# Linear attention with a spiking gate on eight cores: another order of loads, gate groups and output projections

## The diff under test

SyncE's queue issues x chunks 0 and 2 only; chunks 1 and 3 are issued first on ScalarE's queue, ahead of the small constants `cr` and `cf`. The store of the first transposed stripe (`xstore(0)`) moves behind the loads of x 4 to 11, and x 8 to 11 wait for the second half of wg. wg is issued after the statistics of chunks 4 and 5. On TensorE the first halves of the second stripe's q groups run before the gate groups of the first stripe, which are split in two pairs; ScalarE's and VectorE's orders follow, and the banks are dealt out by a table. The first `scores` waits for three gates, and the second stripe's q is waited for behind it. In the second phase `wom(2)` to `wom(7)` come behind their `pjs`, and so do the last two.

```diff
+    GORDER = ([(0, kind, i) for kind in "qkv" for i in range(4)]
+              + [(0, "g", 0), (0, "g", 1)] + [(1, "q", i) for i in range(4)]
+              + [(0, "g", 2), (0, "g", 3)]
...
+    GBANK0 = (0, 1, 2, 4, 5, 6, 7, 0, 1, 2, 4, 5, 6, 4, 0, 1, 2, 7, 5, 6)
...
 (TensorE)
-        for i in range(4):
-            if i % 2 == 0:
-                e.wait_ge(d_wt["wg"][i // 2], 16)
+        xt(4)
+        e.wait_ge(v_xr, 5)
+        xt(5)
+        e.wait_ge(v_xr, 6)
+        for j in range(4):
+            bank_free(gnum(1, "q", j))
+            qkg(1, "q", j, 0, 2 * CH)
+        e.wait_ge(d_wt["wg"][0], 16)
+        for i in range(2):
             bank_free(gnum(0, "g", i))
             qkg(0, "g", i)
-            if i == 0:
-                xt(4)
-            elif i == 1:
-                e.wait_ge(v_xr, 5)
-                xt(5)
-                e.wait_ge(v_xr, 6)
-                for j in range(4):
-                    bank_free(gnum(1, "q", j))
-                    qkg(1, "q", j, 0, 2 * CH)
         xt(6)
         e.wait_ge(v_xr, 7)
         xt(7)
         e.wait_ge(v_xr, 8)
         for j in range(4):
             qkg(1, "q", j, 2 * CH, SW)
+        e.wait_ge(d_wt["wg"][1], 16)
+        for i in range(2, 4):
+            bank_free(gnum(0, "g", i))
+            qkg(0, "g", i)
...
                 else:
-                    e.wait_ge(a_v, 4)
+                    e.wait_ge(a_th, 3)
+                scores(ca)
+                if ca == 0:
+                    e.wait_ge(a_th, 4)
                     e.wait_ge(v_qf, 8)
-                    e.wait_ge(a_th, 2)
-                scores(ca)
...
-                elif n > 1:
+                for n in range(2, 8):
+                    pjs(n)
+                    wom(n)
+            else:
+                for n in range(8 * s, min(8 * s + 8, NB - 2)):
                     wom(n)
                     pjs(n)
+        for n in (NB - 2, NB - 1):
+            pjs(n)
+        for n in (NB - 2, NB - 1):
+            wom(n)
...
 (ScalarE)
+        e.dma_start(out=XB[1][:], in_=x_d[1]).then_inc(d_xb[1], 16)
+        e.dma_start(out=XB[3][:], in_=x_d[3]).then_inc(d_xb[3], 16)
         e.dma_start(out=cr[:], in_=cr_d).then_inc(d_cr, 16)
...
+        xnorm0(4)
         vcopy(0, 2)
...
-        xnorm0(4)
+        for c in range(5, 8):
+            xnorm0(c)
         gate(0, 0)
-        xnorm0(5)
         gate(0, 1)
-        xnorm0(6)
-        gate(0, 2)
-        xnorm0(7)
-        gate(0, 3)
+        if NCH > 8:
+            lnsum(8)
+            lnsq(8)
         for i in range(4):
             phi(1, "q", i)
-            if i == 0 and NCH > 8:
-                lnsum(8)
-            if i == 2 and NCH > 8:
-                lnsq(8)
+        gate(0, 2)
+        gate(0, 3)
...
 (VectorE)
         bn(4)
         bn(5)
+        bn(6)
         xrcopy(4)
         xrcopy(5)
+        bn(7)
...
+                if n < NB - 2:
+                    ot(n)
         for k in range(5):
             count(NB - 1, k)
+        ot(NB - 2)
         gg(NB - 1)
         ot(NB - 1)
...
 (GpSimd)
+        for i in range(2):
+            wload(wv, wv_d, i * 2048, (i + 1) * 2048, d_wt["wv"][i])
+        scale_bias(4)
+        scale_bias(5)
+        for i in range(2):
+            wload(wg, wg_d, i * 2048, (i + 1) * 2048, d_wt["wg"][i])
+        scale_bias(6)
+        scale_bias(7)
...
 (SyncE)
-        for c in range(4):
+        for c in (0, 2):
             xload(c)
-        xstore(0)
         e.wait_ge(d_wt["wv"][1], 16)
         for c in range(4, 8):
             xload(c)
+        e.wait_ge(d_wt["wg"][1], 16)
         for c in range(8, min(12, NCH)):
             xload(c)
+        xstore(0)
         xstore(1)
```

More of the change, by code:

```diff
@@ L182, in build_program @@
     NE = 20
-    GORDER = ([(0, kind, i) for kind in KINDS for i in range(4)]
-              + [(1, "q", i) for i in range(4)]
+    GORDER = ([(0, kind, i) for kind in "qkv" for i in range(4)]
+              + [(0, "g", 0), (0, "g", 1)] + [(1, "q", i) for i in range(4)]
+              + [(0, "g", 2), (0, "g", 3)]
               + [(1, kind, i) for i in range(4) for kind in "kvg"]
               + [(s, kind, i) for s in range(2, NS) for i in range(4) for kind in KINDS])
+    GBANK0 = (0, 1, 2, 4, 5, 6, 7, 0, 1, 2, 4, 5, 6, 4, 0, 1, 2, 7, 5, 6)
     GNUM = {key: n for n, key in enumerate(GORDER)}
@@ L195, in gbank @@
     def gbank(g):
-        return (0, 1, 2, 4, 5, 6, 7)[g % 7] if g < NE else (g - NE) % 3
+        return GBANK0[g] if g < NE else (g - NE) % 3
     def gprev(g):
@@ L488, in pe_program @@
                     fcs(f)
[L489 to L497, removed]
-                elif n > 1:
+            if s == 0:
+                wom(0)
+                wom(1)
+                pjs(0, 0, 28)
+                pjs(1, 0, 28)
+                pjs(0, 28)
+                pjs(1, 28)
+                for n in range(2, 8):
[3 more added lines that the diff above has]
+                for n in range(8 * s, min(8 * s + 8, NB - 2)):
                     wom(n)
                     pjs(n)
+        for n in (NB - 2, NB - 1):
+            pjs(n)
+        for n in (NB - 2, NB - 1):
+            wom(n)
     def act_program(e):
@@ L792, in dve_program @@
                         ).then_inc(v_su, 1)
-        bn(6)
-        bn(7)
         xrcopy(6)
@@ L843, in dve_program @@
                 gg(n)
-                ot(n)
+                if n < NB - 2:
+                    ot(n)
         for k in range(5):
             count(NB - 1, k)
+        ot(NB - 2)
         gg(NB - 1)
@@ L912, in pool_program @@
         scale_bias(0)
+        scale_bias(1)
         for i in range(2, 4):
             wload(wq, wq_d, i * D, (i + 1) * D, d_wq[i])
-        scale_bias(1)
         for i in range(2):
```

## The computation

```python
xn = layernorm(x)
q, k = phi(xn @ W_Q.T), phi(xn @ W_K.T)        # phi(u) = elu(u) + 1; 8 heads of 64
v    = xn @ W_V.T
S = g * S + k v^T ;  z = g * z + k             # token after token
y = (S q) / (z . q + eps) * sigmoid(xn @ W_g.T + b)
s = y @ W_O.T                                  # 512 -> 1024
h = relu(xn @ W_fc.T) ** 2                     # 1024 -> 4096
u = h @ W_proj.T                               # 4096 -> 1024
spikes = mean over 5 steps of (0.9 * mem + u - reset > 1)   # equals counting thresholds that u passes
out = x + s * silu(spikes)
```

## Baseline

| what | value |
|---|---|
| time, median of 3 | 1278.67 us |
| profiled execution | 1278.07 us |
| its span, slowest core | 1276.5 us |
| TensorE busy | 1226.0 us (96%) |
| VectorE busy | 699.5 us (55%) |
| ScalarE busy | 379.2 us (30%) |
| GpSimd busy | 219.9 us (17%) |
| mean granted TensorE clock, slowest core | 0.992 |
| 16 DMA engines, 10 to 40 us, share | 1.01 to 1.06 |
| loads in the first 100 us, median from issue to landing | x 9.0, wv 16.0, wg 23.6 us; store of the first transposed x 11.7 us |

### Its profile

One profiled execution on the slowest core, in us unless ns is written; L12 is line 12 of the kernel. 1 busy time (PEld: TensorE's weight loads), 2 busy tenths in 40 slices (PEclk: granted clock), 3 DMA queues, 4 the chain that ended last, 5 costly groups with the idle time before them and its releaser, 6 DMA issues.

```text
span 1276.5 us, 18380 instructions; the slowest of 8 cores (1274.7 to 1276.5 us)
## 1 busy us (share of the span) xinstructions
PE 1226.0 (96%) x6722; PEld 591.1 (46%) x6850; DVE 699.5 (55%) x1098; ACT 379.2 (30%) x642; POOL 219.9 (17%) x296
## 2 busy tenths in 40 slices
PE   5789999999998999999999999999999999999996
PEld 3355555555543444444444444444444444444443
DVE  4267777776734553654465346536544654465365
ACT  4566666654220032013102300320131023003200
POOL 3145545432201100110011011001100110010011
PEclk9899999999999999999999999999999999999998
DMA  9769888621982211220122022112301220222021
GB/s 191 152 140 181 171 164 170 143 72 32 146 162 53 70 38 33 64 70 17 50 67 67 1 66 72 44 34 60 73 17 50 67 63 4 66 66 50 1 59 50
DMA packets 40889, 98.85 MB, mean 77 GB/s; under 512 B 4321, under 2 KB 12642, under 8 KB 38754
## 3 DMA queue, kind: packets, MB, share of 16 engines
q1 hardware_dynamic: 34320, 75.64, 21.6%
q0 software_dynamic: 6336, 22.02, 13.5%
q10 hardware_dynamic: 146, 0.00, 0.0%
HBM read 90.31 MB, written 29.36 MB: 94 GB/s over the span
## 4 chain that ended last, share of the span: by engine, by line
PE 92%; DMA 3%; DVE 2%; issue 1%; ACT 1%; POOL 1%; SPq 0%; DVEq 0%; ACTq 0%; POOLq 0%
PE pb L331 34%; PE pb L350 34%; PE pb L248 11%; PE pb L369 4%; PE pb L261 4%; DMA wv_sb<-wv 1%; DMA XB<-x_tok 1%; PE pb L235 1%; DVE AT L674 1%; PE pb L297 1%; PE pb L276 1%; PE pb L308 1%; PE pb L315 1%; PE pb L268 1%; DVE AC L733 0%
## 5 line engine op out<-in xcount | busy, mean ns | idle before, releaser
L350 PE MATMUL pb<-pj_sb,HF 128*128 128x512 bf16 x2008 | 450.4, 379 | 2.1
L331 PE MATMUL pb<-XRF,fc_sb 128*128 128x512 bf16 x1756 | 385.9, 379 | 1.9
L350 PEld LDWEIGHTS pb<-pj_sb,HF 128*128 128x128 bf16 x2048 | 200.6, 98 | 242.4 <-issue 1.3
L718 DVE TENSOR_TENSOR HF<-RL,pb 128x512 bf16<-128x512 bf16 x256 | 175.8, 687 | 231.3 <-ACT RL L559 231.3
L331 PEld LDWEIGHTS pb<-XRF,fc_sb 128*128 128x128 bf16 x1792 | 175.3, 98 | 211.4
L559 ACT ACTIVATE RL<-pb 128x512 bf16<-128x512 f32 x256 | 152.8, 597 | 321.6 <-PE pb L331 312.7
L972 POOL TENSOR_TENSOR OT<-OT,XO 128x512 f32<-128x512 f32 x63 | 79.6, 1263 | 808.9 <-DVE OT L748 808.9
L733 DVE SCALAR_TENSOR_TENSOR AC<-pb,AC 128x512 bf16<-128x512 f32 x256 | 176.7, 690 | 7.8
L564 ACT ACTIVATE TG<-AC 128x512 bf16<-128x512 bf16 x64 | 40.2, 629 | 441.9 <-DVE AC L733 441.9
L729 DVE TENSOR_SCALAR AC<-pb 128x512 bf16<-128x512 f32 x64 | 44.2, 691 | 165.6 <-PE pb L350 165.6
L369 PE MATMUL pb<-wo_sb,YBF 128*128 128x512 bf16 x250 | 65.7, 383 | 5.4 <-DVE OT L748 5.1
(11 more groups left out here) (88 smaller groups left out, 872.6 us busy)
## 6 DMA issues: line engine op xcount, KB each, us to landing
XB<-x_tok SPq DMA_DIRECT2D x32, 512.0 KB, 9.7
XO<-x_tok SPq DMA_DIRECT2D x64, 256.0 KB, 4.7
out<-OT SPq DMA_DIRECT2D x64, 256.0 KB, 3.4
fc_sb<-fc POOLq DMA_DIRECT2D x16, 512.0 KB, 10.0
pj_sb<-pj POOLq DMA_DIRECT2D x16, 512.0 KB, 13.1
XRF<-xr_s SPq DMA_DIRECT2D x7, 1024.0 KB, 5.7
xr_s<-XRB SPq DMA_DIRECT2D x4, 1024.0 KB, 10.7
xr_s<-XRA SPq DMA_DIRECT2D x4, 1024.0 KB, 7.4
```

What stands on the lines that cost most here:

```text
L331: m = e.matmul(fbank(f), fc[:, (ft * 8 + dk) * P:(ft * 8 + dk + 1) * P], xr[:, dk * SW:(dk + 1) * SW], start=dk == 0, stop=dk == 7)
L350: m = e.matmul(bank[3 + n % 3], HF[:, ft * SW + t * CH:ft * SW + (t + 1) * CH], pj[:, ft * D + d * FH:ft * D + (d + 1) * FH], start=ft == ...
L718: e.tensor_tensor(out=HF[:, ft * SW:(ft + 1) * SW], in0=RL[f % 2][:], in1=fbank(f), op=ALU.mult)._wait_ge(a_rf, f + 1).then_inc(v_h, 1)
```

## Timing with the edit

The kernel now needs 0.69% less time.

| | before | changed |
|---|---|---|
| time, median | 1278.78 us | 1270.18 us |
| ratio (95% interval) | | 0.9931 (0.9917 to 0.9945), that is 8.8 us |
| profiled execution | 1278.07 us | 1269.94 us |
| its span, slowest core | 1276.5 us | 1268.4 us |
| spans of the eight cores | 1274.7 to 1276.5 us | 1263.0 to 1268.4 us |

The account below looks back on a forecast made before the run. TensorE, busy for 96% of the span, was taken to bound the kernel; start 8, middle 5 and end 1.3 us sum to 14.3 us, one is taken off for the start, giving 1265.5 us, between 1260 and 1273.

Parts of the forecast that it names:

- the start: Between 37 and 76 us, with the store later and x 4 to 7 alone: about 8 of TensorE's 11.4 us of waits go.
- the one taken off: One us subtracted from the sum of 14.3 us, for the start.
- the middle: Third output-projection group: its 5.1 us wait for VectorE's first output tile goes behind the third projection; 5 us.
- the end: Two groups of 0.86 us move behind the last projection: 1.7 us less, perhaps 0.4 given back, so 1.3 us.
- two stores: At the end of the kernel, two stores that now fall together give back perhaps 0.4 us.
- list of four waits: TensorE, 37 to 76 us: 2.66 us for wv, 4.47 for chunk 4, 0.98 for a copy, 3.30 for q's feature map.
- wv lands sooner and chunk 4 is normalised when the v groups end: Step of the start's 8 us: the later store and x 4 to 7 loaded alone shorten TensorE's waits for both.
- this path: Constants behind 1 MB of x delay first transpose 6 us; with chunk 8 holding ScalarE, 1284 us; chance of slower 0.05.

## Afterwards

### Why the prediction was right or wrong

The time, 1270.18 us, lies in the range of 1260 to 1273 us, and the direction was right; the forecast of 1265.5 us was 4.7 us too low. Of the three terms of the sum the largest, the start, failed, and the other two were mis-sized. The time is in the range because the range was wide and a term that was too small made up for part of one that did not come: against the sum the start gave 6.0 us less (its 8 us, less the one taken off), the middle 2.0 us more, the end 0.7 us less.

The main cause of the gain is the second phase, not the start. With only the new order of the output projections the kernel before became 7.8 us faster, of the 8.8 us of the whole change; with only the new start it became 1.0 us faster (2.3 us faster to 0.4 us slower).

*The middle: 5 us forecast, 7.0 us measured (5.7 to 8.3 us).* The mechanism was right: TensorE waited 5.09 us for VectorE's first output tile, and with 32 independent matmuls put ahead the wait is gone. The term was too small, since the price of an idle TensorE was taken as the idle time alone. Behind the wait the four matmuls of the output projection took 1.86 us instead of 1.03 us and the next projection 7.61 us instead of 7.07 us, with the granted clock at 0.50, the 1.2 GHz level, from 396 to 398 us. With this part alone those rows read 1.03 and 7.07 us, and the clock there is 1.00. The wait and the slower matmuls come to 6.5 us.

*The end: 1.3 us forecast, about 0.6 us by the trace.* The prediction had two output projections leave the end, 1.7 us, and 0.4 us given back by two stores. The two groups of 0.86 us did leave the chain. What was given back was not in the stores but in a multiply: GG, VectorE's product of the counts and the tanh, which reads two tiles in SBUF, took 1.79 us instead of 0.69 us beside GpSimd's add of the block before, which had begun 0.03 us earlier. That add was released by the output product that the change put beside the tanh; in the old order it began 6.1 us ahead of the last GG.

*The start: 8 us forecast, 1.0 us measured.* The prediction had 8 us of TensorE's 11.4 us of waits go, since the store comes later and x chunks 4 to 7 are loaded alone. (Its list of four waits left out two of 0.98 and 0.87 us for copies in the same stretch, which stayed.) The failed step is "wv lands sooner and chunk 4 is normalised when the v groups end", wv being the weights of v. The transfers did get shorter, wv 14.23 us instead of 17.80 us and chunk 4 5.97 us instead of 9.69 us, but they began late: wv landed at 38.3 us, later than the 37.1 us of before, and TensorE waited 3.39 us for chunk 4 and 3.82 us for chunk 5. Two things took the gain back, and each was undone by itself:

- The small decay constants (0.5 KB) stood behind two x chunks of 512 KB on ScalarE's queue and landed at 10.7 us; before ScalarE used them at 2.37 us. VectorE's first statistics wait for what ScalarE makes of them, GpSimd issues weights between the statistics, and so the first transpose (17.05 instead of 11.85 us) and wv's issue (23.45 instead of 18.62 us) came 5 us late. The Trainium skill, "DMA: Bandwidth & Descriptors", section "Two DMAs through the same engine are not ordered", says that within one queue of one DMA engine descriptors start in order; the landing behind the bulk agrees with that. With the constants issued first, and nothing else changed, the kernel took 1265.5 us, 4.1 us more gain than the change by the ratios, and the first product with v, a landmark behind the whole start, came at 74.55 us instead of 79.11 us. The prediction had named this path, with a delay of 6 us, but only as the way to a slower kernel; it belonged in the sum at its size.
- ScalarE's new program order puts the decay mask (2.43 us) and two copies of v between the normalising of chunks 4 and 5; before, a table load of 1.28 us and one gate stood there, and TensorE had gate groups to run meanwhile. With the mask moved behind chunk 5 the wait fell from 3.82 to 1.89 us, the landmark came at 76.06 us, and the kernel took 1266.7 us, 2.8 us more gain. The prediction read the changed waits of TensorE from the diff, and didn't follow ScalarE's.

With both undone the kernel took 1263.3 us, below the forecast: by the medians the start then gave 5.4 us more than in the change. The landmark came at 72.23 us on the slowest core, 7.3 us earlier than in the kernel before (one profiled execution of each), so the start could give about what was forecast for it. What still stays is the slow q half (the first 32 q matmuls of the second stripe), 5.92 us in the changed kernel instead of 3.65 us, at a granted clock of 0.50 (the 1.2 GHz level); ahead of it, from 45 to 55 us, TensorE was busy for 2.01 us and the clock fell from 0.96 to 0.50. It stayed in every kernel with the new start (5.5 to 6.5 us on the slowest cores), and no run took it away. It is not all a new loss: the kernel before paid 1.27 us on eight gate matmuls (3.16 us instead of 1.89 us) and 1.06 us on eight v matmuls (2.96 us instead of 1.90 us) behind its own waits, each in 5 us at a mean granted clock of 0.66. What the slow q half is worth is therefore argued, not shown.

### What to carry to other kernels

A load of half a kilobyte that heads a dependency chain goes first on its queue: behind 1 MB here it came 8 us late and took the first statistics, and with them the weight stream, along. When an engine's instructions are put in a new order, follow every engine's own program through the stretch, not only the waits of the one that bounds it. A single wait of the bounding engine can be worth more than its length (here 5.09 us of idle time gave 7.0 us), and independent work of the same engine put ahead of it took it away.

### What the runs showed of the hardware that was not expected

VectorE and GpSimd got in each other's way: 1.10 us on one instruction of 0.69 us. The Trainium skill, "SBUF — State Buffer", section "Who interferes with whom", states that a VectorE instruction with two SBUF inputs contends with a GpSimd instruction that reads SBUF, and that the order of issue decides which of them blocks. The trace agrees: GpSimd's add began first, at 1262.14 us, and took its usual 1.26 us; GG began at 1262.17 us and ended at 1263.96 us. The same 1.79 us appears at this place on all eight cores of the five kernels with the new end, and GG never took over 0.693 us on any core of the three without it. No run moved the add alone, so that the add is the cause rests on this and on the overlap.

In the changed kernel neighbouring cores drift apart. VectorE's first statistics of chunk 4 start at these times, before and after, on cores 0 to 7:

```
before  45.95 45.18  46.15 45.65  47.01 46.35  46.85 45.02
after   43.82 39.56  41.05 43.89  44.55 40.32  39.82 43.85
```

In each pair of neighbours one core gets its chunk 2.8 to 4.3 us after the other, and the spans follow: 1267.6, 1263.0, 1264.5, 1267.0, 1268.4, 1263.7, 1263.9 and 1267.4 us on cores 0 to 7, at granted clocks of 0.994 to 0.996. In the four other traces with the new start the difference is 1.2 to 4.5 us; with the old start and the new order of output projections it is 0.1 to 2.7 us, so it was not quite absent before.

Which of the two is late changes from run to run: in the last run of the changed kernel cores 1, 2, 5 and 6 had the longer spans. The Trainium skill, "HBM Reference", in the lines ahead of "Specifications (TRN2)", says that this memory is shared between pairs of cores, which fits; that the partner's loads are the cause was not tried. The time is that of the slowest core, so a start that gave 0.46 us on core 4 (by the first product with v, 79.57 and 79.11 us) and 4.85 us on core 5 (79.21 and 74.36 us) counts as 0.46.
